# A unit's first products emptied by ScalarE alone, with VectorE's net steps one and two rounds later

## The chip, the cores and the metric

One core of a Trainium2 chip runs the whole program. The metric is the device time of one execution in microseconds, as the median of several runs.

## The reference, cut to what matters

Sixteen audio clips become 750 tokens of 192 features each. A layer of attention with 12 heads of 16 dimensions follows, then a feed-forward layer with one shared and eight routed experts, two per token.

```
h = tokens(x)                      # frames, DFT, mel, log, DCT, projection: (16, 750, 192)
q, k, v = heads(layernorm(h))      # low-rank projections and biases, 12 heads of 16
h = h + softmax((q M_U) (M_V k) / 4) v
x = layernorm(h)
w, idx = gate(x)                   # two of eight experts for each token
def expert(x, e):
    p = (x W1[e] + B1[e]) * (x W3[e] + B3[e])       # 192 -> 2 * 96
    xg, xl = min(p[::2], 7), clip(p[1::2], -7, 7)
    return (xg * sigmoid(1.702 * xg) * (xl + 1)) W2[e] + B2[e]
out = h + sum(w * expert(x, idx)) + shared expert(x)
```

## The kernel before

A clip is worked on in three sections of four heads, and a section has 24 rounds. A round has an "A" tile (scores of which VectorE takes the row maxima) and a "B" tile (scores of which ScalarE takes the exponentials), and TensorE multiplies earlier exponentials by the values in between. All these tiles, 125 x 750 f32 each, go in turn through three PSUM slots, so TensorE may write a tile only when the tile three places before it has been read. Other tiles stand between them in the same slots: "P", the projections of the clip after next, and the feed-forward of clips before, in 13 units per clip of up to 256 rows, three shared and ten routed. A unit is a tile "H" (first products), "G" (the gated result transposed) and "X" (second product, and rows of a later unit transposed). Each engine executes its own list in order, with semaphores between the engines. ScalarE copies the first factor of H out of PSUM, VectorE multiplies it with the second one in PSUM and clamps, ScalarE takes a tanh, and VectorE forms the gate product.

Of the kernel before, what the change touches and what calls it, by code (L numbers as in the profile page):

```python
# [21 lines left out]
B, T = 16, 120000  # L22
# [36 lines left out]
PRE_AFTER = {2: (0, 1), 8: (2,), 10: (3,), 12: (4,), 14: (5,), 16: (6,), 18: (7,), 20: (8,)}  # L59
PRE_RESTS = {k + 1: tiles[0] - 2 for k, tiles in PRE_AFTER.items() if 2 <= tiles[0] < 6}  # L60
PREP_AFTER = {13: (0,), 14: (1,), 18: (2,), 20: (3,)}
PLACE_AFTER = 7
APPLY_AT, HIGH_AT = 10, 16
ADD_AT = (2, 3, 5, 6)
# [110 lines left out]
def build(nc, x, melT, dct, w_proj, b_proj, vqT, uqh, vkT, uk, vvT, uv, bqh, bk, bv, muT, mv, gwT, gb,  # L175
# [4 lines left out]
    with ctx:  # L180
# [57 lines left out]
        h1s = sb("h1s", [128, 2, 2, 2 * I], fp32)  # L238
# [122 lines left out]
        yt_done, yt_moved, yt_stored, yt_gathered = (sem(n) for n in ("yt_done", "yt_moved", "yt_stored", "yt_gathered"))  # L361
# [29 lines left out]
        def tile_read(tile, b, g):  # L391


            kind, k = tile[0], tile[1]
            if kind == "A":
                return [(max_done, 72 * b + 24 * g + k + LEAD + 1)]
            if kind == "B":
                return [(exp_done, 72 * b + 24 * g + k + 1)]
            if kind == "M":
                return [(mT_ready, 3 * b + g + 2)]  # L400
            if kind == "F":
                return [(x2raw_ready, 2 * (b - 1) + k + 1) if k < 2 else ((gate_copied, gate_read)[k - 2], b)]
            if kind == "R":
                return [(place_read, b)]
            if kind == "H":
                return [(hh_ready, U * (b + tile[2]) + k + 1)]
            if kind == "G":
                return [(ggT_ready, U * (b + tile[2]) + k + 1)]
            if kind == "X":
                m, y = b + tile[3], tile[2]  # L410
                return ([(rowsT_ready, (U - SH) * m + k - SH + 1)] if k is not None else []) + (
                    [(yt_moved, U * m + y + 1)] if y is not None else [])
            m = b + tile[2]
            if k < 2:
                return [((xA_ready, xB_ready)[k], m + 1)]
            return [(raw_ready, 4 * m + k - 1) if k < 6 else (v_ready, 3 * m + k - 5)]
# [34 lines left out]
        def _(sp):  # L451
# [103 lines left out]
            def store_rows(m, r):  # L555
                u, n = SH + r, 2 * r
                w = min(2, NT - n)
                sp.wait_ge(yt_moved, U * m + u + 1)
                dst = ys_dram[m % 2][TT * n:TT * (n + w), :].rearrange("(t p) e -> p t e", p=TT)
                sp.dma_start(dst, ybuf[:, n:n + w, :]).then_inc(yt_stored, 16)  # L560
# [73 lines left out]
        def _(pool):  # L634
# [144 lines left out]
            def scatter_rows(m, part):  # L779

                if part == 0:
                    pool.wait_ge(dest_ready, m + 1)
                    pool.wait_ge(rows_lo, m + 1)
                    if m < 2:
                        pool.wait_ge(rows_zeroed, 16 * 8)
                for n in range(J // 2 * part, J // 2 * part + J // 2):
                    P_.indirect_dma_start(  # L787
                        out=xs_dram[m % 2], out_offset=bass.IndirectOffsetOnAxis(ap=dest[:, m % 2, n:n + 1], axis=0),
                        in_=xrow[:, n % J, :], in_offset=None).then_inc(rows_scattered, 16)
# [36 lines left out]
            def body(b):  # L826
                if b >= 1:
                    add_attention(b - 1, 2)
                    ffn_norm(b - 1)
                    if b >= 2:  # L830
                        gather_rows(b - 2)
                    low_rows(b - 1)
                    route(b - 1)
                add_attention(b, 0)
                for part in range(4):
                    if b >= 1:
                        scatter_rows(b - 1, part)
                    if b + 2 < B:
                        third_part(b + 2, part)
                add_attention(b, 1)  # L840
                if b + 3 < B:
                    pre_norm(b + 3)
# [13 lines left out]
            for part in range(4):  # L856
                scatter_rows(B - 1, part)
# [6 lines left out]
        def _(act):  # L864
# [25 lines left out]
            def pre_tile(m, i, s):  # L890
# [8 lines left out]
                elif i < 6:  # L899
# [5 lines left out]
                    if t == 0:  # L905
                        wait(act, parts_stored, 64 * m)
                        wait(act, y_added, m - 3)
                        if m == 0:
                            act.wait_ge(bias_placed, 16 * 24)
                    act.wait_ge(raw_ready, 4 * m + t + 1)  # L910
                    nc.scalar.activation(parts[0:rows, t, 0, :], rest[0:rows, t % 2, :], ACT.Copy).then_inc(part1_ready, 1)
                else:
# [6 lines left out]
                    nc.scalar.activation(dst, src, ACT.Copy).then_inc(v_ready, 1)  # L919

# [56 lines left out]
            def net_tile(tile, b, s):  # L977

                if tile[0] == "H":
                    copy_h1(b + tile[2], tile[1], s)  # L980
                if tile[0] == "G":
# [3 lines left out]
                while late and tile[0] != "H":  # L985
                    tanh(*late.pop())
                if tile[0] == "H":
                    late.append((b + tile[2], tile[1]))

            def att(b, g, tiles):  # L990

                for tile, s in in_slot(tiles):
                    k = tile[1]
                    if tile[0] in "HGX":
                        net_tile(tile, b, s)
# [7 lines left out]
                    if tile[0] == "P":  # L1003
                        pre_tile(b + tile[2], k, s)
                        if 3 <= k < 7:
                            second_part(b + tile[2], k - 3)
# [10 lines left out]
                    while late:  # L1017
                        tanh(*late.pop())
# [11 lines left out]
            def copy_h1(m, u, s):  # L1030
                r, w, n = rows_of(u), tiles_of(u), U * m + u
                act.wait_ge(h_done, n + 1)
                wait(act, hh_ready, n - 1)
                nc.scalar.activation(h1s[0:r, n % 2, 0:w, :], ps[0:r, 2 * s:2 * s + w, 0:2 * I], ACT.Identity,  # L1034
                                     scale=wsc[0:r, 8:9]).then_inc(h1_copied, 1)
# [12 lines left out]
            for tile, s in in_slot(FIRST):  # L1048
                if tile[0] == "P":
                    pre_tile(tile[2], tile[1], s)  # L1050
                    if 3 <= tile[1] < 7:
# [5 lines left out]
            for i, part in enumerate(LAST):  # L1057
# [3 lines left out]
                for tile, s in in_slot(part, last_from(i)):  # L1061
                    if tile[0] in "HGX":
                        net_tile(tile, B, s)
# [4 lines left out]
                    if tile[0] == "F":  # L1068
                        while late:
                            tanh(*late.pop())  # L1070
# [9 lines left out]
        def _(dve):  # L1080
# [226 lines left out]
            open_gates = []  # L1307
# [6 lines left out]
            def net_tile(tile, b, s, k):  # L1314

                if tile[0] == "H":
                    close_gate()
                    swiglu(b + tile[2], tile[1], s)
                    open_gates.append((b + tile[2], tile[1], k))
                if tile[0] == "X" and tile[2] is not None:  # L1320
                    move_y(b + tile[3], tile[2], s)
                if tile[0] == "G":
                    close_gate()

            def att(b, g, tiles, pre=None):
# [3 lines left out]
                for tile, s in in_slot(tiles):  # L1329
# [10 lines left out]
                    if kind in "AB" and open_gates and open_gates[0][2] != k:  # L1340
                        close_gate()
                    if kind in "HGX":
# [5 lines left out]
                    if kind == "B":  # L1348
# [10 lines left out]
                        if g == 1 and b >= 2 and k in ADD_AT:  # L1359
                            add_rows(b - 2, ADD_AT.index(k))  # L1360
# [4 lines left out]
            def swiglu(m, u, s):  # L1365
# [4 lines left out]
                V_.tensor_tensor(hh[0:r, 0:w, :], ps[0:r, 2 * s:2 * s + w, 2 * I:4 * I], h1s[0:r, n % 2, 0:w, :], op=MUL).then_inc(hh_ready, 1)  # L1370
# [16 lines left out]
            def move_y(m, u, s):  # L1387
# [3 lines left out]
                if u < SH:  # L1391
                    dve.wait_ge(hA_free, m + 1)
                    v = hBs[m % 2][:, 2 * u:2 * u + 2, :]
                    V_.tensor_tensor(v, src, v, op=ADD).then_inc(yt_moved, 1)
                else:
                    n = 2 * (u - SH)
                    if u == SH:
                        dve.wait_ge(parts_stored, 64 * min(m + 4, B))
                        wait(dve, y_added, m)
                    V_.tensor_copy(ybuf[:, n:n + w, :], src).then_inc(yt_moved, 1)  # L1400
# [3 lines left out]
            def add_rows(m, step):  # L1404

                if step == 0:
                    chs.begin(m)
                    dve.wait_ge(yt_gathered, 192 * (m + 1))
                k, y = step // 2, hBs[m % 2]
                for j in range(3 * (step % 2), 3 * (step % 2) + 3):  # L1410
                    ins = V_.scalar_tensor_tensor(y[:, j, :], yg[:, k, j, :], share[:, m % 2, k, j:j + 1], y[:, j, :], op0=MUL, op1=ADD)
                if step == 1:
                    chs.link(ins)
                    chs.end()
                if step == 3:
# [20 lines left out]
            def last_part(i):  # L1436
                for tile, s in in_slot(LAST[i], last_from(i)):
                    if tile[0] in "HGX":
                        net_tile(tile, B, s, None)
                    if tile[0] == "F" and tile[1] == 1:  # L1440
# [4 lines left out]
                    if tile[0] == "R":  # L1445
                        for step in range(4):
                            add_rows(B - 2, step)
# [10 lines left out]
            for step in range(4):  # L1458
                add_rows(B - 1, step)
# [5 lines left out]
        def _(pe):  # L1465
# [202 lines left out]
            def att(b, g, tiles, before):  # L1668
# [5 lines left out]
                for p, tile in enumerate(tiles):  # L1674
# [19 lines left out]
                    if kind == "B":  # L1694
# [3 lines left out]
                        if k == TURN_O and not first:  # L1698
                            turn_outputs(3 * b + g - 1)
                    if pending is not None and kind in "AB" and k < 2:  # L1700
# [71 lines left out]

            def net_tile(tile, b, s):
# [8 lines left out]
                if tile[0] == "X":  # L1782
# [5 lines left out]
                    if t is not None:  # L1788
                        if t == SH:
                            pe.wait_ge(table_ready, m + 1)  # L1790
# [21 lines left out]
            for i, part in enumerate(LAST):  # L1812
# [4 lines left out]
                for q, tile in enumerate(part):  # L1817
# [4 lines left out]
                    elif tile[0] == "R":  # L1822
                        place_tile(B - 1, p % 3)
                    else:
# [63 lines left out]
```

## Time and profile before

| what | value |
|---|---|
| time, median of 3 runs | 3314.35 us (3308.41 to 3318.76) |
| profiled execution, its time and its span | 3316.34 us, 3314.6 us |
| TensorE busy | 2821.0 us, 85% of the span |
| VectorE busy | 1981.0 us, 60% |
| ScalarE busy | 1663.5 us, 50% |
| GpSimd busy | 1173.2 us, 35% |
| chain that ended last | TensorE 45%, VectorE 20%, GpSimd 13%, issue 9%, ScalarE 8% |
| granted TensorE clock, mean | 0.9 of full speed |

Busy shares are averages over the span; the chain follows the work back from the last instruction, at each step to what released it. "Issue" is time in which an engine waited for nothing that the profile shows. In a group of instructions, the number after "idle before" is the time that the engine sat idle just ahead of them, with what ended most of it.

### The profile page before, as it was taken

To read this page: it belongs to the slowest core of one execution; us is meant where nothing else is said; L and a number is where in the kernel's file an instruction comes from. 1 tells how busy PE (TensorE), PEld (TensorE's weight loads), DVE (VectorE), ACT (ScalarE), POOL (GpSimd) and SP (SyncE) were. 2 spreads that over 40 slices of the span, in tenths; PEclk is the share of its full clock that TensorE was granted. 3 is DMA by queue.
4 is the path that set the end of the run, shared out by engine and by line. 5 is a ranking of instruction groups with operands and counts; after the bars stand their busy time and mean duration, and the time that the engine had idled before them with its cause. 6 is when DMAs were issued, how large, how long until landed. Compare 5 with 4: busy or idle time off the path is not lost.

```text
span 3314.6 us, 56852 instructions
## 1 busy us (share of the span) xinstructions
PE 2821.0 (85%) x20625; PEld 1540.2 (46%) x20625; DVE 1981.0 (60%) x3916; ACT 1663.5 (50%) x2547; POOL 1173.2 (35%) x1528
## 2 busy tenths in 40 slices
PE   3976998989998998989898999899898989998724
PEld 2543544545454554545444544445454545454412
DVE  3324675666666676766666666756666666657323
ACT  1112665646555555656564555546565655455512
POOL 2153124251616243442516152432425160605151
PEclk8566999989899989999899989989999999788857
DMA  6325234242342333332423323332424324331212
GB/s 167 107 79 97 66 54 106 57 110 61 70 110 66 98 79 103 71 109 56 113 59 85 90 64 99 77 102 61 110 63 113 63 64 108 68 77 49 62 33 81
DMA packets 379501, 274.18 MB, mean 83 GB/s; under 512 B 211713, under 2 KB 359377, under 8 KB 379233
## 3 DMA queue, kind: packets, MB, share of 16 engines
q1 hardware_dynamic: 331934, 214.55, 27.4%
q0 software_dynamic: 46400, 55.54, 6.4%
q8 instruction: 174, 2.85, 0.4%
q10 hardware_dynamic: 898, 0.47, 0.1%
q14 instruction: 95, 0.77, 0.1%
HBM read 154.42 MB, written 114.74 MB: 81 GB/s over the span
## 4 chain that ended last, share of the span: by engine, by line
PE 45%; DVE 20%; POOL 13%; issue 9%; ACT 8%; DMA 3%; SPq 3%; DVEq 0%; POOLq 0%; ACTq 0%
PE ps L1467 42%; DVE negm L1215 8%; POOL parts L795 4%; ACT big L1016 2%; ACT h1s L1034 2%; DVE hh L1370 2%; DMA ys_scratch<-parts 1%; ACT hx L950 1%; DVE hh L1372 1%; DVE gg L1383 1%; DVE ga L1381 1%; DVE st L1160 1%; POOL xs_scratch L787 1%; SPq L454 1%; PE ps L1729 1%
## 5 line engine op out<-in xcount | busy, mean ns | idle before, releaser
L1215 DVE TENSOR_REDUCE negm<-ps 125x1 f32<-125x750 f32 x1152 | 1070.5, 933 | 537.4 <-PE ps L1467 533.8
L1016 ACT ACTIVATE big<-ps 125x750 f32<-125x750 f32 x1152 | 905.2, 791 | 548.8 <-PE ps L1467 547.3
L1467 PE MATMUL ps<-ks,qs 96*125 96x375 bf16 x2304 | 628.4, 357 | 179.7 <-DVE negm L1215 106.8
L1467 PE MATMUL ps<-qs,ks 99*125 99x375 bf16 x2304 | 629.4, 356 | 23.6 <-DVE negm L1215 14.6
L1467 PE MATMUL ps<-big,V 125*32 125x188 f32 (+1 forms) x9216 | 624.9, 349 | 0.2
L1467 PEld LDWEIGHTS ps<-ks,qs 96*125 96x125 bf16 x2304 | 266.6, 143 | 402.8 <-DVE negm L1215 175.7
L1467 PEld LDWEIGHTS ps<-qs,ks 99*125 99x125 bf16 x2304 | 254.9, 141 | 318.2 <-issue 220.2
L689 POOL TENSOR_TENSOR h0t<-h0t,onrm 125x384 f32<-125x384 f32 x48 | 48.5, 1011 | 997.7 <-DVE onrm L1246 997.7
L1370 DVE TENSOR_TENSOR hh<-ps,h1s 128x384 f32<-128x384 f32 (+2 forms) x208 | 112.8, 542 | 422.2 <-ACT h1s L1034 422.0
L1034 ACT ACTIVATE h1s<-ps,wsc 128x384 f32<-128x384 f32 (+2 forms) x208 | 118.5, 570 | 458.6 <-PE ps L1467 458.6
L1467 PEld LDWEIGHTS ps<-big,V 125*32 125x32 f32 x9216 | 192.5, 111 | 326.1 <-issue 309.7
L795 POOL DMA_INDIRECT parts<-ys_scratch,dest x192 | 236.2, 1230 | 262.8 <-DMA ys_scratch<-parts 209.0
L787 POOL DMA_INDIRECT xs_scratch<-hx,dest x192 | 240.7, 1254 | 114.0 <-DVE share L1304 65.0
L1028 ACT ACTIVATE xTs<-ps 128x1024 f16<-128x1024 f16 (+1 forms) x160 | 154.6, 967 | 72.7 <-PE ps L1729 72.7
L1467 PE MATMUL ps<-w2e,ggT 97*128 (+1 forms) x800 | 178.1, 344 | 8.5 <-ACT ggT L1041 8.5
L1467 PE MATMUL ps<-wAh,xTs 128*128 x608 | 154.5, 337 | 13.2 <-DVE negm L1215 5.6
L714 POOL TENSOR_TENSOR parts<-rest,parts 128x750 bf16<-128x750 f32 x64 | 98.2, 1535 | 127.9 <-ACT parts L924 126.8
L1467 PEld LDWEIGHTS ps<-w2e,ggT 97*128 97x128 f32 (+1 forms) x800 | 130.1, 193 | 20.0 <-issue 15.7
L904 ACT ACTIVATE rest<-ps 128x750 f32<-128x750 f32 x64 | 50.7, 793 | 151.6 <-PE ps L1467 140.8
L1729 PE MATMUL ps<-idh,hx 128*128 128x128 f16 x1216 | 95.8, 221 | 33.4 <-DMA hx<-xs_scratch 33.0
L704 POOL TENSOR_TENSOR rstd<-ve,neghalf 125x6 f32<-125x6 f32 x16 | 21.8, 1361 | 251.5 <-DVE ve L1169 251.5
L1046 ACT ACTIVATE th<-hh 128x192 f32<-128x192 f32 (+2 forms) x208 | 74.4, 358 | 67.0 <-DVE hh L1372 66.6
(225 smaller groups left out, 3892.4 us busy)
## 6 DMA issues: line engine op xcount, KB each, us to landing
hx<-xs_scratch SPq DMA_DIRECT2D x48, 768.0 KB, 5.0
ys_scratch<-parts SPq DMA_DIRECT2D x144, 192.0 KB, 2.0
qs<-qk_scratch SPq DMA_DIRECT2D x288, 93.8 KB, 3.7
ks<-qk_scratch SPq DMA_DIRECT2D x288, 93.8 KB, 4.4
qk_scratch<-parts SPq DMA_DIRECT2D x32, 562.5 KB, 8.6
h_scratch<-h0t SPq DMA_DIRECT2D x16, 562.5 KB
hn<-h_scratch SPq DMA_DIRECT2D x16, 562.5 KB
h0t<-h_scratch SPq DMA_DIRECT2D x16, 562.5 KB
```

The costliest lines, as they stand in the source:

```text
L714: P_.tensor_tensor(parts[0:rows, t, 2, :], rest[0:rows, t % 2, :], parts[0:rows, t, 1, :], op=SUB).then_inc(parts_ready, 1)
L787: P_.indirect_dma_start(out=xs_dram[m % 2], out_offset=bass.IndirectOffsetOnAxis(ap=dest[:, m % 2, n:n + 1], axis=0), in_=xrow[:, n % J, : ...
L795: P_.indirect_dma_start(out=yg[:, k, j, :], out_offset=None, in_=ys_dram[m % 2], in_offset=bass.IndirectOffsetOnAxis(ap=dest[:, m % 2, J * ...
L904: nc.scalar.activation(halves(rest[0:rows, t % 2, :]), slot(s, rows), ACT.Copy).then_inc(raw_ready, 1)
L1016: nc.scalar.activation(halves(probs[:, i % 2, h, :]), slot(s, TP), ACT.Exp).then_inc(exp_done, 1)
L1028: nc.scalar.activation(xTs[:, u % 2, 0:w], ps[:, 2 * s, :].bitcast(fp16)[:, 0:w], ACT.Copy).then_inc(rowsT_ready, 1)
L1034: nc.scalar.activation(h1s[0:r, n % 2, 0:w, :], ps[0:r, 2 * s:2 * s + w, 0:2 * I], ACT.Identity, scale=wsc[0:r, 8:9]).then_inc(h1_copied, 1)
L1046: nc.scalar.activation(th[0:r, 0:w, :], hh[0:r, 0:w, 0:I], ACT.Tanh, scale=ALPHA / 2).then_inc(tanh_ready, 1)
L1215: V_.tensor_reduce(negm[:, n:n + 1], slot(s, TP), axis=AX.XY, op=MAX, negate=True).then_inc(max_done, 1)
L1370: V_.tensor_tensor(hh[0:r, 0:w, :], ps[0:r, 2 * s:2 * s + w, 2 * I:4 * I], h1s[0:r, n % 2, 0:w, :], op=MUL).then_inc(hh_ready, 1)
L1467: return nc.tensor.matmul(o, l, r, start=start, stop=stop)
L1729: ins = nc.tensor.transpose(o[:, c0:c0 + 128], hx[:, (n + i) % RING, 128 * k:128 * k + 128], idh[:])
```

## The change

ScalarE copies both factors of H to SBUF in one instruction, and H's slot is free after it. VectorE multiplies and clamps a round later, both factors from SBUF, and forms the gate product in the round after that; the tanh follows a round's exponential. ScalarE, not VectorE, moves the second products of routed units to SBUF. In the projections, the three steps that split a result into bf16 parts stand one, two and three rounds after its tile's round, behind the exponential where they are ScalarE's, and the tiles P stand at other rounds. The additions of the routed rows are spread over seven rounds, the scatters over five parts, and the first routed unit's experts are read from the table earlier. The scaling now goes by `wsc[6]` for both factors, where it was the product of both scales (`wsc[8]`) for one.

```diff
-PRE_AFTER = {2: (0, 1), 8: (2,), 10: (3,), 12: (4,), 14: (5,), 16: (6,), 18: (7,), 20: (8,)}
-PRE_RESTS = {k + 1: tiles[0] - 2 for k, tiles in PRE_AFTER.items() if 2 <= tiles[0] < 6}
+PRE_AFTER = {2: (0,), 5: (1,), 9: (2,), 11: (3,), 13: (4,), 15: (5,), 17: (6,), 19: (7,), 21: (8,)}
+PRE_FIRST, PRE_RESTS, PRE_SECOND = ({k + d: tiles[0] - 2 for k, tiles in PRE_AFTER.items() if 2 <= tiles[0] < 6} for d in (1, 2, 3))
 PREP_AFTER = {13: (0,), 14: (1,), 18: (2,), 20: (3,)}
-PLACE_AFTER = 7
+PLACE_AFTER = 8
 APPLY_AT, HIGH_AT = 10, 16
-ADD_AT = (2, 3, 5, 6)
+ADD_AT = {0: (0, 2), 1: (2, 3), 2: (3, 5), 3: (5, 7), 5: (7, 9), 6: (9, 11), 7: (11, 12)}
...
-        h1s = sb("h1s", [128, 2, 2, 2 * I], fp32)
+        h1s = sb("h1s", [128, 2, 4 * I], fp32)
...
             if kind == "H":
-                return [(hh_ready, U * (b + tile[2]) + k + 1)]
+                return [(h1_copied, U * (b + tile[2]) + k + 1)]
             if kind == "G":
                 return [(ggT_ready, U * (b + tile[2]) + k + 1)]
             if kind == "X":
                 m, y = b + tile[3], tile[2]
                 return ([(rowsT_ready, (U - SH) * m + k - SH + 1)] if k is not None else []) + (
-                    [(yt_moved, U * m + y + 1)] if y is not None else [])
+                    [] if y is None else [(yt_added, SH * m + y + 1)] if y < SH else [(yt_moved, (U - SH) * m + y - SH + 1)])
...
-                    if t == 0:
-                        wait(act, parts_stored, 64 * m)
-                        wait(act, y_added, m - 3)
-                        if m == 0:
-                            act.wait_ge(bias_placed, 16 * 24)
-                    act.wait_ge(raw_ready, 4 * m + t + 1)
...
+            def first_part(m, t):
+                rows = 128 if t % 2 == 0 else E - 128
+                if t == 0:
+                    wait(act, parts_stored, 64 * m)
+                    wait(act, y_added, m - 3)
+                    if m == 0:
+                        act.wait_ge(bias_placed, 16 * 24)
+                act.wait_ge(raw_ready, 4 * m + t + 1)
+                nc.scalar.activation(parts[0:rows, t, 0, :], rest[0:rows, t % 2, :], ACT.Copy).then_inc(part1_ready, 1)
...
-            def net_tile(tile, b, s):
+            def net_tile(tile, b, s, k):
 
                 if tile[0] == "H":
                     copy_h1(b + tile[2], tile[1], s)
+                    late.append((b + tile[2], tile[1], k))
                 if tile[0] == "G":
                     copy_ggT(b + tile[2], tile[1], s)
                 if tile[0] == "X" and tile[1] is not None:
                     copy_rowsT(b + tile[3], tile[1], s)
-                while late and tile[0] != "H":
-                    tanh(*late.pop())
-                if tile[0] == "H":
-                    late.append((b + tile[2], tile[1]))
+                if tile[0] == "X" and tile[2] is not None and tile[2] >= SH:
+                    copy_y(b + tile[3], tile[2], s)
 
...
-                    while late:
-                        tanh(*late.pop())
+                    while late and late[0][2] != k:
+                        tanh(*late.pop()[:2])
+                    if ("P", 0, 2) in tiles and k in PRE_SECOND:
+                        second_part(b + 2, PRE_SECOND[k])
+                    if ("P", 0, 2) in tiles and k in PRE_FIRST:
+                        first_part(b + 2, PRE_FIRST[k])
...
             def copy_h1(m, u, s):
                 r, w, n = rows_of(u), tiles_of(u), U * m + u
                 act.wait_ge(h_done, n + 1)
-                wait(act, hh_ready, n - 1)
-                nc.scalar.activation(h1s[0:r, n % 2, 0:w, :], ps[0:r, 2 * s:2 * s + w, 0:2 * I], ACT.Identity,
-                                     scale=wsc[0:r, 8:9]).then_inc(h1_copied, 1)
+                wait(act, hh_ready, n)
+                nc.scalar.activation(h1s[0:r, 0:w, :], ps[0:r, 2 * s:2 * s + w, 0:4 * I], ACT.Identity,
+                                     scale=wsc[0:r, 6:7]).then_inc(h1_copied, 1)
+
+            def copy_y(m, u, s):
+                n, w = 2 * (u - SH), tiles_of(u)
+                act.wait_ge(yt_done, U * m + u + 1)
+                if u == SH:
+                    act.wait_ge(parts_stored, 64 * min(m + 4, B))
+                    wait(act, y_added, m)
+                src = ps[:, 2 * s + 1, 0:w * E].rearrange("p (t e) -> p t e", e=E)
+                nc.scalar.activation(ybuf[:, n:n + w, :], src, ACT.Copy).then_inc(yt_moved, 1)
 
...
             def net_tile(tile, b, s, k):
 
                 if tile[0] == "H":
-                    close_gate()
-                    swiglu(b + tile[2], tile[1], s)
-                    open_gates.append((b + tile[2], tile[1], k))
-                if tile[0] == "X" and tile[2] is not None:
+                    open_nets.append((b + tile[2], tile[1], k))
+                if tile[0] == "X" and tile[2] is not None and tile[2] < SH:
                     move_y(b + tile[3], tile[2], s)
-                if tile[0] == "G":
-                    close_gate()
 
...
+                    if kind in "AB" and open_nets and open_nets[0][2] != k:
+                        m, u, _ = open_nets.pop()
+                        swiglu(m, u)
+                        open_gates.append((m, u, k))
...
-            def swiglu(m, u, s):
+            def swiglu(m, u):
 
                 r, w, n = rows_of(u), tiles_of(u), U * m + u
                 dve.wait_ge(h1_copied, n + 1)
                 wait(dve, gg_ready, n)
-                V_.tensor_tensor(hh[0:r, 0:w, :], ps[0:r, 2 * s:2 * s + w, 2 * I:4 * I], h1s[0:r, n % 2, 0:w, :], op=MUL).then_inc(hh_ready, 1)
+                V_.tensor_tensor(hh[0:r, 0:w, :], h1s[0:r, 0:w, 2 * I:4 * I], h1s[0:r, 0:w, 0:2 * I], op=MUL).then_inc(hh_ready, 1)
                 dve.wait_ge(hh_ready, n + 1)
...
-                if u < SH:
-                    dve.wait_ge(hA_free, m + 1)
-                    v = hBs[m % 2][:, 2 * u:2 * u + 2, :]
-                    V_.tensor_tensor(v, src, v, op=ADD).then_inc(yt_moved, 1)
-                else:
-                    n = 2 * (u - SH)
-                    if u == SH:
-                        dve.wait_ge(parts_stored, 64 * min(m + 4, B))
-                        wait(dve, y_added, m)
-                    V_.tensor_copy(ybuf[:, n:n + w, :], src).then_inc(yt_moved, 1)
+                dve.wait_ge(hA_free, m + 1)
+                v = hBs[m % 2][:, 2 * u:2 * u + 2, :]
+                V_.tensor_tensor(v, src, v, op=ADD).then_inc(yt_added, 1)
 
...
-            def add_rows(m, step):
-
-                if step == 0:
+            def add_rows(m, n0, n1):
+
+                if n0 == 0:
                     chs.begin(m)
                     dve.wait_ge(yt_gathered, 192 * (m + 1))
-                k, y = step // 2, hBs[m % 2]
-                for j in range(3 * (step % 2), 3 * (step % 2) + 3):
+                y = hBs[m % 2]
+                for n in range(n0, n1):
+                    k, j = n // J, n % J
                     ins = V_.scalar_tensor_tensor(y[:, j, :], yg[:, k, j, :], share[:, m % 2, k, j:j + 1], y[:, j, :], op0=MUL, op1=ADD)
-                if step == 1:
-                    chs.link(ins)
-                    chs.end()
-                if step == 3:
+                    if n == J - 1:
+                        chs.link(ins)
+                        chs.end()
+                if n1 == 2 * J:
                     ins.then_inc(y_added, 1)
 
...
+            def first_experts(m, i):
+                if i == 0:
+                    pe.wait_ge(table_ready, m + 1)
+                    held[SH] = []
+                held[SH].append(expert_of(SH, i))
+
```

## Rows read from the trace of the kernel before

**Rows 1.** The page's costliest groups: copy and product of H, and the exponential.

```profile
L1016 ACT ACTIVATE big<-ps 125x750 f32<-125x750 f32 x1152 | 905.2, 791 | 548.8 <-PE ps L1467 547.3
...
L1370 DVE TENSOR_TENSOR hh<-ps,h1s 128x384 f32<-128x384 f32 (+2 forms) x208 | 112.8, 542 | 422.2 <-ACT h1s L1034 422.0
L1034 ACT ACTIVATE h1s<-ps,wsc 128x384 f32<-128x384 f32 (+2 forms) x208 | 118.5, 570 | 458.6 <-PE ps L1467 458.6
```

**Rows 2.** TensorE's waits: for whom, us in total, times, longest in us.

```profile
PE ps L1467 <- DVE negm L1215: 127.0, 213, 2.8
PE ps L1467 <- ACT big L1016: 49.6, 77, 1.5
...
PE ps L1760 <- DVE gg L1383: 18.2, 25, 4.4
PE ps L1467 <- DVE hh L1370: 13.2, 43, 0.5
```

**Rows 3.** The timeline in mid-run (start us, us, engine, instruction): one clamp.

```profile
1573.15 2.15 DVE L1372 TENSOR_SCALAR hh<-hh 125x192 f32<-125x192 f32 x1
```

More of the change, by code:

```diff
@@ L360, in build @@
             sem(n) for n in ("h_done", "h1_copied", "hh_ready", "xg_ready", "tanh_ready", "gg_ready", "gg_turned", "ggT_ready"))
-        yt_done, yt_moved, yt_stored, yt_gathered = (sem(n) for n in ("yt_done", "yt_moved", "yt_stored", "yt_gathered"))
+        yt_done, yt_moved, yt_added, yt_stored, yt_gathered = (sem(n) for n in ("yt_done", "yt_moved", "yt_added", "yt_stored", "yt_gathered"))
         bias_split, bias_placed, ch_place, ch_sum, ch_gate = (sem(n) for n in ("bias_split", "bias_placed", "ch_place", "ch_sum", "ch_gate"))
@@ L557, in store_rows @@
                 w = min(2, NT - n)
-                sp.wait_ge(yt_moved, U * m + u + 1)
+                sp.wait_ge(yt_moved, (U - SH) * m + r + 1)
                 dst = ys_dram[m % 2][TT * n:TT * (n + w), :].rearrange("(t p) e -> p t e", p=TT)
@@ L785, in scatter_rows @@
                         pool.wait_ge(rows_zeroed, 16 * 8)
-                for n in range(J // 2 * part, J // 2 * part + J // 2):
+                for n in range(2 * part + 2 if part > 0 else 0, 2 * part + 4):
                     P_.indirect_dma_start(
@@ L839, in body @@
                         third_part(b + 2, part)
+                if b >= 1:
+                    scatter_rows(b - 1, 4)
                 add_attention(b, 1)
@@ L855, in _ @@
             route(B - 1)
-            for part in range(4):
+            for part in range(5):
                 scatter_rows(B - 1, part)
@@ L904, in pre_tile @@
                     nc.scalar.activation(halves(rest[0:rows, t % 2, :]), slot(s, rows), ACT.Copy).then_inc(raw_ready, 1)
-                    if t == 0:
-                        wait(act, parts_stored, 64 * m)
-                        wait(act, y_added, m - 3)
-                        if m == 0:
-                            act.wait_ge(bias_placed, 16 * 24)
-                    act.wait_ge(raw_ready, 4 * m + t + 1)
-                    nc.scalar.activation(parts[0:rows, t, 0, :], rest[0:rows, t % 2, :], ACT.Copy).then_inc(part1_ready, 1)
                 else:
@@ L984, in net_tile @@
                     copy_rowsT(b + tile[3], tile[1], s)
-                while late and tile[0] != "H":
-                    tanh(*late.pop())
-                if tile[0] == "H":
-                    late.append((b + tile[2], tile[1]))
+                if tile[0] == "X" and tile[2] is not None and tile[2] >= SH:
+                    copy_y(b + tile[3], tile[2], s)
             def att(b, g, tiles):
+                now = 0
                 for tile, s in in_slot(tiles):
                     k = tile[1]
+                    if tile[0] in "AMB":
+                        now = k
                     if tile[0] in "HGX":
-                        net_tile(tile, b, s)
+                        net_tile(tile, b, s, now)
                     if ("F", 0) in tiles and tile[0] == "B":
@@ L1004, in att @@
                         pre_tile(b + tile[2], k, s)
-                        if 3 <= k < 7:
-                            second_part(b + tile[2], k - 3)
                     if tile[0] == "F" and k < 2:
@@ L1050, in _ @@
                     pre_tile(tile[2], tile[1], s)
+                    if 2 <= tile[1] < 6:
+                        first_part(tile[2], tile[1] - 2)
                     if 3 <= tile[1] < 7:
@@ L1062, in _ @@
                     if tile[0] in "HGX":
-                        net_tile(tile, B, s)
+                        net_tile(tile, B, s, None)
+                    while late and tile[0] != "H":
+                        tanh(*late.pop()[:2])
                     if tile[0] == "F" and tile[1] < 2:
@@ L1067, in _ @@
                         copy_logits(B - 1, s)
-                    if tile[0] == "F":
-                        while late:
-                            tanh(*late.pop())
                     if tile[0] == "F" and tile[1] == 3:
@@ L1305, in places @@
                 chq.end()
-            open_gates = []
+            open_nets, open_gates = [], []
             def close_gate():
@@ L1359, in att @@
                         if g == 1 and b >= 2 and k in ADD_AT:
-                            add_rows(b - 2, ADD_AT.index(k))
+                            add_rows(b - 2, *ADD_AT[k])
                         t = PRE_RESTS.get(k)
@@ L1437, in last_part @@
                 for tile, s in in_slot(LAST[i], last_from(i)):
+                    if tile[0] in "HG":
+                        close_gate()
                     if tile[0] in "HGX":
                         net_tile(tile, B, s, None)
+                    while open_nets:
+                        m, u, _ = open_nets.pop()
+                        swiglu(m, u)
+                        open_gates.append((m, u, None))
                     if tile[0] == "F" and tile[1] == 1:
@@ L1445, in last_part @@
                     if tile[0] == "R":
-                        for step in range(4):
-                            add_rows(B - 2, step)
+                        add_rows(B - 2, 0, 2 * J)
                         places(B - 1, s)
@@ L1457, in _ @@
                 last_part(i)
-            for step in range(4):
-                add_rows(B - 1, step)
+            add_rows(B - 1, 0, 2 * J)
         @block.tensor
@@ L1699, in att @@
                             turn_outputs(3 * b + g - 1)
+                        if g == 2 and b >= 1 and k < 2:
+                            first_experts(b - 1, k)
                     if pending is not None and kind in "AB" and k < 2:
@@ L1787, in net_tile @@
                         second_product(m, y, s, held[y])
-                    if t is not None:
-                        if t == SH:
-                            pe.wait_ge(table_ready, m + 1)
+                    if t is not None and t > SH:
                         held[t] = [expert_of(t, i) for i in range(tiles_of(t))]
@@ L1823, in _ @@
                         place_tile(B - 1, p % 3)
+                        first_experts(B - 1, 0)
+                        first_experts(B - 1, 1)
                     else:
```

## The prediction

> Where the change acts TensorE sets the pace, and it loses time whenever one of the three rotating product slots is read late. Of its waits, 127.0 us end with VectorE's row maximum, 49.6 us with ScalarE's exponential, 18.2 us with the gate product and 13.2 us with the product that empties a unit's slot [rows 2]. These are 208 us together, and the change touches all four.
>
> Before, a first-products slot is read twice, one read behind the other: 570 ns on ScalarE and 542 ns on VectorE, in order. Now ScalarE reads it in one pass of up to 768 columns; by the exponential's 791 ns for 750 I estimate 0.81 us, so that the slot comes free some 0.3 us sooner, 208 times [rows 1]. More important, VectorE no longer sits waiting for that copy (422.0 us of idle before the product) while the next score tile's maximum queues behind the product and two clamps [rows 1]. Its steps move into later rounds, behind a maximum each. I expect about 45 of the 127 us and 8 of the 13 us to go [rows 2]. The projection parts behind the exponentials should return 20 of the 49.6 us.
>
> Against this, ScalarE pays 0.24 us more in each unit, 50 us of busy time, and takes over the moves of the routed outputs, each bounded by the 570 ns of a copy as wide [rows 1]. The gate product closes two rounds later, just ahead of its transpose: I add 8 us to the 18.2 [rows 2]. The sum is 45 + 8 + 20 - 8 = 65 us, off 3314.35: about 3250 us. A steadier TensorE may add to it, since its granted clock falls in stretches with gaps.
>
> The strongest way to the other side: the product now reads only SBUF, and VectorE's steps there stretch beside GpSimd, as one clamp did to 2.15 us [rows 3]; if maxima queue behind such steps and exponentials behind the longer copies, 0.25 us for each unit, the time is 3366 us.
>
> I predict 3250 us, from 3190 to 3312, with chances of 0.75 for faster, 0.10 for the same and 0.15 for slower.

## The result, and the profile after

The changed kernel is slower.

| | before | after |
|---|---|---|
| time, median | 3311.38 us (3288.19 to 3318.76, 4 runs) | 3421.01 us (3408.20 to 3433.66, 4 runs) |
| ratio to before, 95% interval | | 1.0343 [1.0278, 1.0408] |
| profiled span | 3314.6 us | 3422.1 us |
| TensorE busy / idle (span less busy) | 2821.0 / 493.6 us | 2832.9 / 589.2 us |
| VectorE, ScalarE busy | 1981.0, 1663.5 us | 1910.4, 1786.7 us |
| granted clock, whole span / 400 to 2900 us | 0.90 / 0.95 | 0.895 / 0.92 |

Each ratio with its interval is over executions in the faster of two states that a kernel shows, the medians are over all executions, and so a ratio is not the quotient of the medians beside it.

Of the 107.5 us between the two spans 95.6 us are idle time of TensorE, and 11.9 us busy time. From the page's costliest groups of the kernel after (busy us, mean ns of one, then idle before them):

```profile
L1234 DVE TENSOR_REDUCE negm<-ps 125x1 f32<-125x750 f32 x1152 | 1071.8, 935 | 892.5 <-PE ps L1484 887.6
L1021 ACT ACTIVATE big<-ps 125x750 f32<-125x750 f32 x1152 | 911.2, 793 | 414.0 <-PE ps L1484 410.0
...
L1043 ACT ACTIVATE h1s<-ps,wsc 128x768 f32<-128x768 f32 (+2 forms) x208 | 182.3, 876 | 512.0 <-PE ps L1484 512.0
...
L1779 PE MATMUL ps<-idf,gg 128*96 128x128 f32 (+1 forms) x400 | 91.3, 312 | 258.5 <-DVE gg L1402 226.0
...
L1389 DVE TENSOR_TENSOR hh<-h1s 128x384 f32<-128x384 f32 (+2 forms) x208 | 128.2, 617 | 110.2 <-ACT h1s L1043 109.6
...
L1484 PE MATMUL ps<-wAh,xTs 128*128 x608 | 178.9, 382 | 8.2 <-issue 3.1
```

VectorE's idle time ahead of the product fell from 422.2 us [rows 1] to 110.2 us, as the change meant it to. But the idle time ahead of the maxima rose from 537.4 us to 892.5 us: VectorE now waits for TensorE, which is late. In the kernel before this group read:

```profile
L1215 DVE TENSOR_REDUCE negm<-ps 125x1 f32<-125x750 f32 x1152 | 1070.5, 933 | 537.4 <-PE ps L1467 533.8
```

TensorE now waits above all at the transposes G (L1779, L1760 before). Its waits in the kernel after (for whom, us in total, times, longest):

```profile
PE ps L1779 <- DVE gg L1402: 226.0, 148, 4.3
...
PE ps L1779 <- ACT big L1021: 32.5, 47, 0.9
...
PE ps L1484 <- DVE negm L1234: 23.0, 54, 1.1
PE ps L1484 <- ACT big L1021: 21.1, 37, 0.8
PE ps L1484 <- ACT parts L1053: 18.3, 62, 0.3
...
PE ps L1484 <- ACT h1s L1043: 0.4, 1, 0.4
```

Against [rows 2] the waits for the maxima (127.0 to 23.0 us) and for H's slot (13.2 to 0.4 us) are nearly gone, and that for the gate product has risen from 18.2 us to 226.0 us, 1.5 us at a time. At G 240.3 us were added (207.8 us for the gate product and 32.5 us for exponentials), and the waits for maxima, exponentials and H's slot fell by 145.3 us; the difference, 95.0 us, is about what TensorE's idle time rose by, so its other waits nearly cancel. One such unit, from the timeline of the kernel after (start us, us, engine, instruction, idle before):

```profile
1710.17 0.94 DVE L1234 TENSOR_REDUCE negm<-ps 125x1 f32<-125x750 f32 x1 [5.49 <-PE ps L1484]
...
1710.89 0.49 PE L1484 MATMUL ps<-ks,qs 96*125 96x375 bf16 x2
...
1711.03 0.55 DVE L1389 TENSOR_TENSOR hh<-h1s 128x384 f32<-128x384 f32 x1
...
1711.61 0.26 DVE L1391 TENSOR_SCALAR hh<-hh 128x192 f32<-128x192 f32 x1
...
1711.76 0.53 PE L1484 MATMUL ps<-qs,ks 99*125 99x375 bf16 x2
1711.78 0.25 DVE L1392 TENSOR_SCALAR hh<-hh 128x192 f32<-128x192 f32 x1
1711.90 0.36 ACT L1064 ACTIVATE th<-hh 128x192 f32<-128x192 f32 x1
1711.95 0.93 DVE L1234 TENSOR_REDUCE negm<-ps 125x1 f32<-125x750 f32 x1
...
1712.80 0.35 DVE L1400 SCALAR_TENSOR_TENSOR ga<-th,hh 128x192 f32<-128x192 f32 x1
1713.18 0.36 DVE L1402 SCALAR_TENSOR_TENSOR gg<-hh,ga 128x192 f32<-128x192 f32 x1
...
1713.69 0.40 PE L1779 MATMUL ps<-idf,gg 128*96 128x128 f32 x2 [1.39 <-DVE gg L1402]
```

Between 1710.17 and 1713.54 VectorE does a maximum, the product, two clamps, a second maximum and the gate product, almost without a pause: 3.37 us. TensorE has issued both rounds' score tiles and their value products by 1712.3 us, and then stands for 1.39 us. The maximum of the second round is ready for VectorE at 1711.4 us, when its scores end, but the product and the clamps are still before it. In the kernel before, product and clamps were done in H's own round, and the gate product came ahead of the second round's maximum, not behind it:

```profile
1673.54 0.92 DVE L1215 TENSOR_REDUCE negm<-ps 125x1 f32<-125x750 f32 x1
...
1674.38 0.34 DVE L1381 SCALAR_TENSOR_TENSOR ga<-th,hh 128x192 f32<-128x192 f32 x1
...
1674.76 0.36 DVE L1383 SCALAR_TENSOR_TENSOR gg<-hh,ga 128x192 f32<-128x192 f32 x1
...
1675.04 0.93 DVE L1215 TENSOR_REDUCE negm<-ps 125x1 f32<-125x750 f32 x1
...
1675.33 0.38 PE L1760 MATMUL ps<-idf,gg 128*96 128x128 f32 x2
```

### The profile page after: what moved, and what is told of

It reads as the page before. It is cut to its first block, busy times and chain, and to the rows that moved or that the text cites. A ratio compares the mean times of both kernels' runs of the same rounds, so it can differ in the third digit from the quotient of the medians.

```text
span 3422.1 us, 56840 instructions
## 1 busy us (share of the span) xinstructions
PE 2832.9 (83%) x20625; PEld 1578.7 (46%) x20625; DVE 1910.4 (56%) x3756; ACT 1786.7 (52%) x2707; POOL 1190.6 (35%) x1528
## 4 chain that ended last, share of the span: by engine, by line
PE 53%; DVE 16%; issue 12%; ACT 7%; POOL 7%; DMA 3%; SPq 1%; DVEq 0%; POOLq 0%; ACTq 0%
PE ps L1484 48%; DVE negm L1234 5%; ACT big L1021 3%; DVE hh L1389 3%; PE ps L1779 2%; POOL parts L795 2%; DVE gg L1402 2%; DVE ga L1400 1%; PE ps L1748 1%; DVE hh L1391 1%; POOL xs_scratch L787 1%; PE ps L1571 1%; ACT xTs L1037 1%; DMA h_scratch<-h0t 1%; DVE hh L1392 1%
## 5 line engine op out<-in xcount | busy, mean ns | idle before, releaser
L1234 DVE TENSOR_REDUCE negm<-ps 125x1 f32<-125x750 f32 x1152 | 1071.8, 935 | 892.5 <-PE ps L1484 887.6
L1484 PE MATMUL ps<-ks,qs 96*125 96x375 bf16 x2304 | 620.5, 354 | 85.6 <-issue 33.9
L1043 ACT ACTIVATE h1s<-ps,wsc 128x768 f32<-128x768 f32 (+2 forms) x208 | 182.3, 876 | 512.0 <-PE ps L1484 512.0
L1484 PEld LDWEIGHTS ps<-ks,qs 96*125 96x125 bf16 x2304 | 291.5, 146 | 239.1 <-issue 87.8
L1779 PE MATMUL ps<-idf,gg 128*96 128x128 f32 (+1 forms) x400 | 91.3, 312 | 258.5 <-DVE gg L1402 226.0
L1484 PE MATMUL ps<-w2e,ggT 97*128 (+1 forms) x800 | 186.9, 357 | 11.4 <-ACT ggT L1059 11.3
L1389 DVE TENSOR_TENSOR hh<-h1s 128x384 f32<-128x384 f32 (+2 forms) x208 | 128.2, 617 | 110.2 <-ACT h1s L1043 109.6
L1779 PEld LDWEIGHTS ps<-idf,gg 128*96 128x96 f32 (+1 forms) x400 | 38.6, 136 | 321.3 <-ACT big L1021 186.1
L1484 PE MATMUL ps<-wAh,xTs 128*128 x608 | 178.9, 382 | 8.2 <-issue 3.1
L1059 ACT ACTIVATE ggT<-ps 96x256 f32<-96x256 f32 (+1 forms) x208 | 77.2, 371 | 174.0 <-PE ps L1779 173.8
L1484 PEld LDWEIGHTS ps<-w2e,ggT 97*128 97x128 f32 (+1 forms) x800 | 139.2, 204 | 24.0 <-issue 18.3
```

What stands on the lines that cost most here:

```text
L1043: nc.scalar.activation(h1s[0:r, 0:w, :], ps[0:r, 2 * s:2 * s + w, 0:4 * I], ACT.Identity, scale=wsc[0:r, 6:7]).then_inc(h1_copied, 1)
L1059: nc.scalar.activation(ggT[0:I, n % 2, 0:w], ps[0:I, 2 * s, 0:w], ACT.Copy).then_inc(ggT_ready, 1)
L1234: V_.tensor_reduce(negm[:, n:n + 1], slot(s, TP), axis=AX.XY, op=MAX, negate=True).then_inc(max_done, 1)
L1389: V_.tensor_tensor(hh[0:r, 0:w, :], h1s[0:r, 0:w, 2 * I:4 * I], h1s[0:r, 0:w, 0:2 * I], op=MUL).then_inc(hh_ready, 1)
L1484: return nc.tensor.matmul(o, l, r, start=start, stop=stop)
L1779: ins = nc.tensor.transpose(ps[0:I, 2 * s, TT * i:TT * i + r], gg[0:r, n % 2, i, :], idf[0:r, 0:r])
```

## The experiments

Four kernels. Each ratio is to runs of the kernel before on the same chip (3281.47 us for the first three, 3295.65 us for the fourth).

**The tiles G half a round to a round later (g_later).** VectorE and ScalarE keep the changed order; only TensorE comes to G later, as a rule right behind the next unit's first products.

```diff
-            if r < 6:
-                put(after, 7 + 3 * r, ("G", SH + r, -1))
+            if r > 0:
+                put(inside, 5 + 3 * r, ("G", SH + r - 1, -1))
...
-        put(after, 1, ("G", SH + 6, -2))
...
-            put(after, 3 * r - 17, ("G", SH + r, -2))
+            put(inside, 3 * r - 19, ("G", SH + r - 1, -2))
+        put(inside, 11, ("G", SH + 9, -2))
```

The shared units' G are moved in the same way.

> The changed kernel, with nothing moved but the place of the tiles G in TensorE's order: each stands half a round to a round later, behind the first products of the next unit where there is one (for the last of a group, behind the next A tile). All VectorE and ScalarE work and its order by rounds stay as changed. Theory 1 (TensorE stands at G because the gate product now follows the maximum of its own round): the 226.0 us of TensorE's wait at G for the gate product fall below 40 us, the first products of routed units come back from 0.38 us towards 0.34 us, and the time falls to 3180 to 3290 us. Theory 2 (ScalarE's extra 123 us of work delays exponentials and so the slots): the time stays above 3380 us, with the wait moved to ScalarE's tiles. Theory 3 (VectorE's product from SBUF, stretched beside GpSimd, holds up the maxima): the time stays above 3380 us, with the wait moved to the maxima.

Measured: 3304.39 us, ratio 1.0104 [1.0024, 1.0185]. The waits of TensorE in it:

```profile
PE ps L1484 <- DVE negm L1234: 93.2, 142, 1.3
PE ps L1484 <- issue: 73.4, 107, 2.6
PE ps L1779 <- DVE gg L1402: 46.5, 34, 4.3
PE ps L1748 <- ACT h1s L1043: 43.9, 98, 0.5
```

The 226.0 us became 46.5 us, and some 2.4% of the time came back (1.0343 to 1.0104) with ScalarE's added work and VectorE's later steps still there. Theory 1 named the right place and missed both sizes: the wait lies above its 40 us, and the time 14 us above its range, on a chip on which the kernel before took 30 us less. The maxima hold TensorE again (93.2 us), the new order of tiles has a wait of its own (43.9 us for the copy of H), and for 73.4 us, 18.6 us in the kernel before, the profile names no cause. Theories 2 and 3 wanted 3380 us or more.

**VectorE's steps and the tanh back at their rounds (steps_back).** ScalarE's single copy, its moves of the routed products and the projection parts stay as changed.

```diff
                 if tile[0] == "H":
-                    open_nets.append((b + tile[2], tile[1], k))
+                    close_gate()
+                    swiglu(b + tile[2], tile[1])
+                    open_gates.append((b + tile[2], tile[1], k))
...
-                    while late and late[0][2] != k:
+                    while late:
```

> The changed kernel with VectorE's net steps and ScalarE's tanh back at the rounds where they stood: product and clamps in H's own round, right behind ScalarE's copy, gate product in the next round. ScalarE still empties H alone in one copy, still moves the routed second products, and the projection parts still follow the exponentials. Theory 1 (the later rounds of the steps are the cost): the wait at G falls to 15 to 50 us, and the time to 3230 to 3310 us, so that the rest of the change is worth nothing to 80 us of gain. Theory 2 (ScalarE's extra work): 3380 to 3430 us. Theory 3 (products from SBUF beside GpSimd): 3380 to 3430 us, with 0.6 us or more for a product.

Measured: 3254.10 us, ratio 0.9909 [0.9862, 0.9957]. The waits of TensorE, in an execution of 3289.62 us, 1.1% above its median:

```profile
PE ps L1486 <- DVE negm L1234: 86.1, 166, 2.1
PE ps L1486 <- ACT parts L1053: 71.4, 84, 1.3
PE ps L1486 <- ACT big L1021: 39.8, 51, 2.7
...
PE ps L1781 <- DVE gg L1404: 17.3, 13, 4.3
```

As theory 1 had it: without the later rounds the rest of the change is 0.9% faster than the kernel before, and the wait at G is back at 17.3 us. ScalarE is still busy for 1772.1 us and the product still takes 610 ns on average, so neither of them makes the loss, and nor do the projections, the additions and the scatters, which stay as changed. The tanh went back together with VectorE's steps, so its own share is not told apart.

**The gate product a round later, in the kernel before (gate_late).**

```diff
-                    if kind in "AB" and open_gates and open_gates[0][2] != k:
+                    if kind in "AB" and open_gates and (k - open_gates[0][2]) % TILES > 1:
```

> The kernel before, with one thing changed: the gate product is taken one round later, behind the maximum of the round whose end is G. The product and the clamps stay in H's round, ScalarE and the projections stay as before. Theory 1: TensorE's wait at G rises from 18.2 us to 80 to 180 us and the time by 40 to 130 us, to 3350 to 3440 us. Theories 2 and 3 (ScalarE's load, products from SBUF): within 15 us of the kernel before, since neither is touched.

Measured: 3413.03 us, ratio 1.0441 [1.0349, 1.0532].

```profile
PE ps L1760 <- DVE gg L1383: 136.9, 104, 3.8
PE ps L1760 <- ACT big L1016: 77.1, 86, 1.6
PE ps L1467 <- DVE negm L1215: 57.6, 86, 1.5
```

This line alone, with ScalarE's work and H's slot as before, costs 131.6 us (3413.03 less 3281.47), just above what theory 1 gave, and at least as much as the whole change (1.0343). The wait at G for the gate product and for exponentials makes 214.0 us.

**The gate product ahead of the second round's maximum (gate_first).** In the changed kernel:

```diff
                     if kind == "A":
+                        if open_gates and open_gates[0][2] != k:
+                            close_gate()
                         amax(72 * b + 24 * g + k + LEAD, s, (k + LEAD) % TILES)
```

> The changed kernel with one thing moved: VectorE takes the gate product ahead of the maximum of the second round after H, not behind it. Product and clamps stay one round later than before, ScalarE's part stays as changed. Theory 1a (the gate product behind that maximum is the cost): the maximum's 0.93 us leave the chain ahead of G, less what VectorE now waits for the tanh, so that the wait at G for the gate product falls from 226.0 us to 40 to 130 us, and the ratio to the kernel before from 1.034 to between 1.000 and 1.022. Theory 1b (product and clamps in the later round are the cost by themselves): the wait at G stays above 180 us and the ratio above 1.025.

Measured: 3461.39 us, ratio 1.0522 [1.0450, 1.0595]. Neither theory fits: the wait at G fell to 138.4 us, nearly where 1a had it, and the time rose. The waits of TensorE:

```profile
PE ps L1781 <- DVE gg L1404: 138.4, 139, 3.5
PE ps L1486 <- DVE negm L1234: 82.7, 224, 1.1
```

and the first line of its page:

```profile
PE 2896.1 (84%) x20625; PEld 1584.0 (46%) x20625; DVE 1924.2 (56%) x3756; ACT 1784.7 (52%) x2707; POOL 1188.5 (34%) x1528
```

The maximum now comes later instead (82.7 us of wait, 23.0 us in the changed kernel), and VectorE waits 53.2 us for the tanh. Idle time of TensorE is 557.8 us (3453.9 less 2896.1), 31 us less than in the changed kernel; its busy time is 63 us more, at a mean granted clock of 0.877 where the changed kernel had 0.895. So to exchange the two steps inside the round does not help: product, clamps, gate product and two maxima stay in the two rounds ahead of G. Why the lower clock is granted more often there stays open.

## Why the prediction was wrong

**The cause.** VectorE's net steps now stand in the two rounds between a unit's first products and the transpose G of its gate product, together with the score maxima of these rounds: 3.37 us of VectorE work where TensorE has about 2.1 us left to do from the first of these maxima on (1710.17 to 1712.3 us, in one unit read from the timeline of the kernel after). TensorE then stands at G: 226.0 us in 148 waits for the gate product, where it was 18.2 us in 25 waits before. With these steps and the tanh back at their old rounds, and all the rest of the change kept, the kernel took 3254.10 us, 0.9909 [0.9862, 0.9957] of the kernel before, against 1.0343 [1.0278, 1.0408] for the whole change. With TensorE coming to G later and nothing else moved, the wait fell to 46.5 us and the ratio to 1.0104 [1.0024, 1.0185]. And the gate product alone put one round later in the kernel before made that kernel slower, 1.0441 [1.0349, 1.0532]. Multiplied, 0.9909 and 1.0441 give 1.035, close to the whole change.

**The step that failed.** The prediction saw that the gate product closes "two rounds later, just ahead of its transpose" (two rounds behind H, where it had been one), and added 8 us for it to the wait of 18.2 us at G. This term of its sum failed: the wait measured 207.8 us more, with another 32.5 us at G behind exponentials. The sum was to be had from the trace of before: behind the scores of the round that ends with G, with the gate product moved there, VectorE has a maximum of 0.93 us and the two steps of the gate product, 0.34 and 0.36 us, to do, 1.63 us; TensorE has only a value product and a score tile, under 1 us. That is 0.7 us or more of standing for each of 208 units, some 145 us by this estimate, before the product and the clamps (1.06 us in the unit read from the kernel after) are counted that now push the second maximum back. The prediction took it as true that work which is moved off one round finds room in the next.

**What was right.** The waits that the change was aimed at fell by more than forecast: the maxima's by 104.0 us where 45 us were expected, H's slot's by 12.8 us where 8 us were, and the exponentials' by 28.5 us where 20 us were, though 32.5 us of waiting for exponentials came up at G. Much of that was no gain, since a TensorE that already stood at G has less to wait for afterwards: with TensorE coming to G later, the maxima's wait was back at 93.2 us. With the steps back at their old rounds the maxima's wait was 86.1 us, 40.9 us less than before, close to the 45 us, and the exponentials' 39.8 us, 9.8 us less. But a wait took their place that the prediction named, at 570 ns or less for each move, and left out of its sum: 71.4 us for ScalarE's moves of the routed second products. In the one execution traced of that kernel, of 3289.62 us, TensorE's idle time was 525.6 us, against 493.6 us before, and its busy time 2762.3 us, against 2821.0 us. So the rest of the change is worth 0.9%, some 30 us, and it is not shown that this comes from shorter waits. ScalarE's single copy was also sized too low: estimated at 0.81 us for 768 columns, it took 0.90 us.

**The other side.** The time lies on the side that the prediction had called the less likely, but not by its way. It had the slower side from products that read only SBUF and stretch beside GpSimd, and from exponentials behind longer copies. Both effects are there: the copy of H rose from a mean of 570 to 876 ns, and the product of the 125-row units from 557 to 862 ns. But both are also in the kernel with VectorE's steps and the tanh put back at their old rounds (610 ns for a product on average, ScalarE busy for 1772.1 us), which is faster than before.

**The clock.** A "steadier TensorE" was to add to the gain; it went the other way. In the stretch from 400 to 2900 us the granted clock fell from 0.95 to 0.92, and a group of the first products of the routed units, which come shortly behind G, went from a mean of 337 ns to 382 ns. With TensorE coming to G later it was 335 ns. The group in the kernel before and in the kernel after:

```profile
L1467 PE MATMUL ps<-wAh,xTs 128*128 x608 | 154.5, 337 | 13.2 <-DVE negm L1215 5.6
```

```profile
L1484 PE MATMUL ps<-wAh,xTs 128*128 x608 | 178.9, 382 | 8.2 <-issue 3.1
```

## What to carry to other kernels

Before a step is moved to a later slot of an engine's order, add up what that engine must do between the step's new place and the first one who needs the result, and set it against what the consumer still has to do in the meantime; the wait that the move takes away says nothing about it. When a producer moves by a round, move its consumer too: coming to G later took the wait for the gate product from 226.0 us to 46.5 us, though that kernel was still 1% slower than the kernel before. A share of 60% busy on VectorE hid this, because within the rounds around a unit it had no time to spare.

## What the runs showed of the hardware

A short stand of TensorE can cost more than its own length. After a stand of 1.64 us at G the following unit's first products ran at the lower of the two clock levels, 1.2 GHz; after a stand of 1.39 us the next unit's ran at 2.4 GHz. The longer stand, in front of a transpose that already took 0.63 us instead of 0.40 us:

```profile
1702.44 0.63 PE L1779 MATMUL ps<-idf,gg 128*96 128x128 f32 x2 [1.64 <-DVE gg L1402]
```

Two stretches of the kernel after, each within a unit's first products (window, length, busy us and count of TensorE, weight loads, VectorE, ScalarE, GpSimd, granted clock, DMA share, GB/s):

```profile
1704.40:1707.60 3.20, 3.20 (x15) 1.57 (x11) 0.28 (x1) 0.00 (x0) 3.20 (x5) 0.50 0.06 20
1714.80:1716.40 1.60, 1.60 (x14) 1.02 (x11) 0.58 (x1) 0.00 (x0) 0.00 (x0) 1.00 0.00 0
```

About as many matmuls take 3.20 us in the one and 1.60 us in the other, so the first unit paid its stand about twice over. One pair does not show that the stand brought the lower clock; all units together point that way. Of the 144 full routed units in the trace of the kernel after, the 72 with the longer stands at G had 25 whose first products ran at a mean granted clock under 0.6, and the 72 with the shorter stands had two; with the gate product alone a round later in the kernel before it was 15 and nine. In the kernel before it was five of all 144, so a stand at G is not the only way to it. The Trainium skill, page "TensorE: Matmul & The Clock Gate", section "A second HAM failure mode: psum-queue depth-cycling", tells of a kernel whose short pauses between groups of matmuls, there from cycling through PSUM, made the clock swing between its two levels, at a cost between the bursts. This trace shows the like where the pauses are waits at G, with 0.95 falling to 0.92 in mid-run. The changed kernel with the gate product taken ahead of the second maximum shows the cost by itself: 31 us less idle and 63 us more busy than the changed kernel, at a mean granted clock of 0.877 against 0.895, and a longer time (ratios to the kernel before of 1.0522 and 1.0343).

VectorE's product of 125 x 384 took 557 ns when one input came from PSUM, and 862 ns on average, up to 2.96 us, when both came from SBUF; those of 128 x 384 took 550 ns. The Trainium skill, page "GPSIMD Engine Reference", section "1. Specifications", has the SBUF interfaces of GpSimd shared with VectorE, with contention for VectorE instructions that have two SBUF inputs. The traces agree. Of the 48 products of 125 x 384 in the kernel after, 31 overlapped an arithmetic instruction of GpSimd and took 1021 ns on average; the other 17 took 573 ns. None of the products of 128 x 384 there overlapped one. With one input in PSUM, in the kernel before, the 18 that overlapped one took 557 ns, as the other 30 did.
